# Two layers of a language model: one block instead of three, and the order of expert groups chosen on the chip

**Profiler page.** The page is one execution under the profiler, slowest core; times in us unless marked ns, Lnnn a source line. Parts: engine busy times, 40 slices in busy tenths (PEclk is TensorE's granted clock), DMA queues, the critical chain, the costliest instruction groups (busy, mean ns, idle before and its releaser), DMA issues.

```text
span 1688.3 us, 23762 instructions
## 1 busy us (share of the span) xinstructions
PE 1499.6 (89%) x7290; PEld 1081.1 (64%) x7291; DVE 786.8 (47%) x2520; ACT 589.8 (35%) x1111; POOL 499.8 (30%) x526
## 2 busy tenths in 40 slices
PE   3688879618999999999989999999899999999995
PEld 2577768515665756667656666767576777766773
DVE  4156555510000000000146777878587877735543
ACT  0233333202212122121424435454444534335553
POOL 4456675130000000000333422424142110105565
PEclk8899989858999999999997999999899999989998
DMA  3400110013203221220110211102021002124331
GB/s 134 143 3 28 30 48 19 13 65 116 88 21 102 90 77 51 90 82 21 50 35 29 66 60 38 54 11 63 3 63 32 32 26 88 54 70 135 104 86 48
DMA packets 66862, 99.99 MB, mean 59 GB/s; under 512 B 13064, under 2 KB 51569, under 8 KB 65746
## 3 DMA queue, kind: packets, MB, share of 16 engines
q1 hardware_dynamic: 49282, 62.74, 11.7%
q0 software_dynamic: 17488, 36.10, 6.7%
HBM read 62.71 MB, written 41.07 MB: 61 GB/s over the span
## 4 chain that ended last, share of the span: by engine, by line
PE 66%; DVE 5%; issue 4%; ACT 1%; DMA 1%; POOL 0%; DVEq 0%; POOLq 0%; SPq 0%; ACTq 0%
PE banks L1487 13%; PE banks L1478 13%; PE banks L1293 5%; PE banks L1572 4%; PE banks L1558 4%; PE banks L1305 4%; PE banks L1320 3%; PE banks L1341 3%; PE banks L1322 3%; PE banks L1321 3%; PE banks L1350 2%; PE banks L1381 1%; PE banks L1306 1%; PE banks L345 1%; PE banks L1566 1%
## 5 line engine op out<-in xcount | busy, mean ns | idle before, releaser
L1478 PE MATMUL banks<-lin_xT_area,lin_w_area 128*128 128x512 f32 x512 | 225.5, 598 | 4.7 <-DVE lin_xT_area L2142 3.2
L1487 PE MATMUL banks<-lin_w_area,all_big 128*128 128x256 f32 x1024 | 225.7, 381 | 4.0 <-ACT all_big L1761 3.8
L1487 PEld LDWEIGHTS banks<-lin_w_area,all_big 128*128 128x128 f32 x1024 | 193.2, 190 | 36.0 <-issue 9.5
L1636 ACT ACTIVATE lin_w_area<-banks,all_f_shift,all_f_scale 128x512 f32<-128x512 f32 x128 | 99.4, 777 | 268.0 <-PE banks L1293 267.9
L1761 ACT ACTIVATE all_big<-banks,all_b1T 128x512 f32<-128x512 f32 x128 | 87.6, 687 | 293.9 <-PE banks L1478 293.9
L1478 PEld LDWEIGHTS banks<-lin_xT_area,lin_w_area 128*128 128x128 f32 x512 | 97.5, 192 | 123.4 <-issue 98.5
L450 POOL DMA_INDIRECT early_cat<-in_L_tok_emb_dram,front_row_now x128 | 129.0, 1008 | 85.9 <-issue 55.3
L2146 DVE TENSOR_TENSOR lin_y_area<-banks,lin_b_area 128x256 f32<-128x256 f32 x64 | 27.2, 424 | 245.8 <-PE banks L1487 245.8
L1223 POOL DMA_DIRECT2D out_moe<-lin_y_area x16 | 12.3, 769 | 429.5 <-DVE lin_y_area L2146 429.5
L1899 DVE TENSOR_TENSOR lin_x_area<-banks,all_causal 128x768 f32<-128x768 f32 x128 | 122.1, 954 | 20.9 <-PE banks L1322 9.6
L1305 PEld LDWEIGHTS banks<-lin_w_area 64*128 64x128 f32 x512 | 41.9, 193 | 120.7 <-issue 99.9
(11 more groups left out here) (308 smaller groups left out, 2652.6 us busy)
## 6 DMA issues: line engine op xcount, KB each, us to landing
lin_w_area<-in_L_ffn_W_dram SPq DMA_DIRECT2D x16, 1024.0 KB, 8.9
rows_moe<-early_zeros SPq DMA_DIRECT2D x8, 1024.0 KB, 10.3
lin_x_area<-rows_moe SPq DMA_DIRECT2D x16, 512.0 KB, 3.9
out_moe<-lin_y_area POOLq DMA_DIRECT2D x16, 512.0 KB, 3.4
lin_xn<-rows_moe SPq DMA_DIRECT2D x39, 128.0 KB, 2.1
all_big<-in_L_ffn_expert_w_dram SPq DMA_DIRECT2D x8, 512.0 KB, 7.1
lin_y_area<-all_h SPq DMA_DIRECT2D x8, 512.0 KB
lin_late_area<-in_L_ffn_expert_w_dram SPq DMA_DIRECT2D x8, 512.0 KB, 5.5
```

The costliest lines, as they stand in the source:

```text
L1478: ins = pe.matmul(H_BANKS[n % 2], W1[p][:, k, n * P:(n + 1) * P], mxT[q][:, k, :], start=k == 0, stop=k == DC - 1)
L1487: ins = pe.matmul(Y_BANKS[t % 2][:, 0:D], hT[q][:, k, t * P:(t + 1) * P], W2[p][:, k, :], start=k == 0, stop=k == HC - 1)
L1636: act.activation(ex[u % RING][:], F_BANK, ACT.Exp, scale=c.f_scale[:], bias=c.f_shift[:])\
```

**Starting point.**

| what | value |
|---|---|
| measured, median of 3 runs | 1696.53 us (1692.1 to 1696.71) |
| the profiled execution, its own time and its span | 1689.93 us, 1688.3 us |
| TensorE matmul busy | 1499.6 us, 89% |
| TensorE weight load busy | 1081.1 us, 64% |
| VectorE, ScalarE, GpSimd busy | 786.8, 589.8, 499.8 us (47%, 35%, 30%) |
| DMA | 99.99 MB, mean 59 GB/s |

**Task.**

```python
h = tok(x)                       # 4 embedding tables of 256, 64, 64, 16 columns, projected to 256
h = h + attn0(layernorm(h))      # softmax attention, no heads: (x QK) x^T, then av VO
h = h + ffn0(layernorm(h))       # 8 experts, top 2, 1024 places each: gelu(x W1 + b1) W2 + b2
h = h + attn1(layernorm(h))      # 16 heads, linear attention with random features, chunks of 128
h = h + ffn1(layernorm(h))       # 8 experts, top 1, then a layer norm
```

```python
logits = xf @ Wr + br
topv, topi = top_k(logits, 2)
gates = softmax(topv)
sel = one_hot(topi).sum(1); rank = cumsum(sel, 0) - sel
keep = (sel > 0) & (rank < 1024)
out[e] = gelu(xg[e] @ W1[e] + b1[e]) @ W2[e] + b2[e]      # summed back by token, times its gate
```

**Patch.** All three functions now return one program per engine, and a single block runs them one behind the other. The tiles of set-up and front are cut out of areas that the later stages own. Each unit of the first experts loads the weights that it needs, so an expert's weights are loaded for each of its two groups. VectorE works out, when six pairs are placed, which groups of 512 are already full, and writes an order of the 16 groups in which the first two are full ones. Their rows and weights are loaded while the seventh and eighth pairs are still in the front. The eighth pair's transposes, router and ranks, which stood at the end of the front, stand between the matmuls of the first unit. In the front each half of a pair's gathers has a semaphore of its own, and some PSUM banks change.

```diff
+MOE0_EARLY = 2
...
# setup, vector
-            dve.tensor_copy(ids_f[:], ids[:]).then_inc(ids_float, 1)
-            step(dve.memset(c.zeros[:], 0.0))
+        dve.tensor_copy(ids_f[:], ids[:]).then_inc(ids_float, 1)
...
+        step.run(dve.memset(c.zeros[:], 0.0))
+        dve.wait_ge(consts, 12)
...
# front
-        gathered = sem("gathered")
+    gathered = [sem(f"gathered{p}") for p in two]
...
-        Q, S, E, X = 0, 2, 4, 6
+    Q, S, E, X = (0, 6), 2, 4, (1, 7)
...
# front, gather
-                for i in range(4):
-                    for n in range(PT):
+            for n in range(PT):
+                for i in range(4):
...
-                            bounds_check=CUTS[i + 1] - CUTS[i] - 1, oob_is_err=False).then_inc(gathered, 16)
+                        bounds_check=CUTS[i + 1] - CUTS[i] - 1, oob_is_err=False).then_inc(gathered[n // TT], 16)
...
# front, turn_rows
-                    pe.wait_ge(gathered, (j + 1) * (16 * 4 * PT))
...
+            pe.wait_ge(gathered[p], (j + 1) * (16 * 4 * TT))
...
# front, end of tensor, scalar and vector
-            turn_x2(PAIRS - 1)
-            router(PAIRS - 1)
-            ranks(PAIRS - 1)
+        return turn_x2, router, ranks
...
-            copy_x2(PAIRS - 1)
-            rows_copy(PAIRS - 1)
-            egaps(PAIRS - 1)
+        return copy_x2, rows_copy, egaps
...
+        def order_groups():
+            for g in range(CAP // GROUP):
+                step(dve.tensor_scalar(group_full[:, g * EXP:(g + 1) * EXP], c.base0[:], float((g + 1) * GROUP), None,
+                                       ALU.is_ge))
...
+            step(dve.tensor_scalar(c.group_row[:], group_no[:], float(GROUP), None, ALU.mult))
+            step.run(dve.tensor_scalar(group_at[:], group_no[:], float(EXP), -float(EXP), ALU.is_ge, ALU.mult))
+            step.run(dve.tensor_tensor(c.group_expert[:], group_no[:], group_at[:], ALU.add))
+            dve.sem_inc(order_known, 1)
...
             for j in (PAIRS - 2, PAIRS - 1):
                 maxima(j)
+                if j == PAIRS - 1:
+                    order_groups()
                 choose(j - 1)
                 if j == PAIRS - 2:
                     norm_x(j + 1)
+                else:
+                    between()
                 add_norm(j)
                 place(j - 1)
-            choose(PAIRS - 1)
-            place(PAIRS - 1)
+        return choose, place
...
# middle, sync
-            load_x(group_rows(0, 0, 0), 0)
-            load_w(0, 0)
-            load_x(group_rows(0, 0, 1), 1)
-            load_w(1, 1)
-            with sp.Fori(0, LAST - 1) as j:
-                load_pair(j, LOOP_ORDER, LOOP_ORDER)
...
+        def next_group(u, q):
+            wait_apart(sp, c.passed, m["x_turned"], u + 1)
+            load_x(u + 2, q)
+            wait_apart(sp, c.passed, m["y_ready"], (u + 1) * GT + 1)
+            load_w(u + 2, q)
+
+        sp.wait_ge(c.order_known, 1)
+        sp.wait_ge(c.front["emb_ready"], 2 * PAIRS)
+        load_w(0, 0)
+        sp.wait_ge(c.front_sent, 16 * 2 * PT * (PAIRS - 2))
+        load_x(0, 0)
+        load_x(1, 1)
+        load_w(1, 1)
+        sp.wait_ge(c.front_sent, 16 * 2 * PT * PAIRS)
+        with sp.Fori(0, LAST // 2) as i:
+            for q in two:
+                next_group(i * 2 + q, q)
...
# middle, tensor
+        def last_routing(n):
+            if n == 3:
+                turn_x2_last(PAIRS - 1)
+            elif n == 4:
+                router_last(PAIRS - 1)
+            elif n == 6:
+                ranks_last(PAIRS - 1)
+
+        turn_rows(1, 0, FIRST_X_BANKS)
+        pe.wait_ge(c.front["o_added"], PAIRS)
+        layer1(0, 1, 0, last_routing)
+        turn_rows(1, 1, X_BANKS)
+        layer2(0, 0)
+        layer1(1, 1, 1)
+        turn_rows(2, 0, X_BANKS)
+        layer2(1, 1)
+        with pe.Fori(1, LAST // 2) as i:
+            for q in two:
+                layer1(i * 2 + q, i + 1, q)
+                turn_rows(i + 1 + q, 1 - q, X_BANKS)
+                layer2(i * 2 + q, q)
...
# middle, scalar
+        act.activation(mxT[0][:, 0, :], FIRST_X_BANKS[0], ACT.Copy).then_inc(m["xT_left"], 1)
+        act.activation(mxT[0][:, 1, :], FIRST_X_BANKS[1], ACT.Copy).then_inc(m["xT_right"], 1)
+        act.wait_ge(c.order_known, 1)
+        e = expert_of(0)
+        for k in range(HC):
+            gelu(0, e, k, 0)
+            if k == 3:
+                copy_x2_last(PAIRS - 1)
+        move_right(1, 1)
+        egaps_last(PAIRS - 1)
+        rows_copy_last(PAIRS - 1)
...
# middle, vector
+        choose_last(PAIRS - 1)
+        move_left(1, 1)
+        place_last(PAIRS - 1)
+        add_all_b2(0, 1, 0)
...
# lm_tower
-            setup(nc, c, a)
-            front(nc, c, a)
...
-        middle(nc, c, a)
+        block = ctx.enter_context(nc.Block())
+        @block.tensor
+        def _(pe):
+            set_tensor(pe)
+            tensor(pe, front_tensor(pe))
```

More of the change, by code:

```diff
@@ L132, in scope, with carve, take @@
     return sb, sem
+def carve(area):
+    at = [0]
+    def take(shape, dt=F32):
+        n = 1
+        for k in shape[1:]:
+            n *= k
+        ap = area[0:shape[0], at[0]:at[0] + n]
+        at[0] += n
+        if dt is not F32:
+            ap = ap.bitcast(dt)
+        if len(shape) == 3:
+            ap = ap.rearrange("p (a b) -> p a b", a=shape[1])
+        if len(shape) == 4:
+            ap = ap.rearrange("p (a b c) -> p a b c", a=shape[1], b=shape[2])
+        return ap
+    return take
 def rows(ap):
@@ L138, in rows @@
     return ap.rearrange("(a n) -> a n", a=1).to_broadcast([P, n])
[L142 to L199, removed]
-            dve.tensor_copy(ids_f[:], ids[:]).then_inc(ids_float, 1)
-            step(dve.memset(c.zeros[:], 0.0))
-            dve.wait_ge(turned, 1)
-            step.run(dve.tensor_copy(idt[:], c.bank[7][:, 0:TILES]))
-            for i in range(4):
[L206 to L214, removed]
@@ new lines, in setup, with sync, gpsimd, tensor @@
+def setup(nc, ctx, c, a):
+    _, sem = scope(nc, ctx, "set")
+    ids = c.small([TILES, P], I32)
+    ids_f = c.small([TILES, P])
+    idt = c.small([P, TILES])
+    sel = [c.small([P, 4, TILES]) for n in range(2)]
+    ids_loaded = sem("ids_loaded")
+    ids_float = sem("ids_float")
+    consts = sem("consts")
+    ident_ready = sem("ident_ready")
+    turned = sem("turned")
+    def sync(sp):
+        sp.dma_start(ids[:], a.x.rearrange("b (u p) -> (b u) p", p=P)).then_inc(ids_loaded, 16)
+    def gpsimd(pool):
+        pool.memset(c.ident[:], 0.0).then_inc(consts, 1)
+        pool.memset(c.ones[:], 1.0).then_inc(consts, 1)
+        pool.wait_ge(consts, 2)
+        pool.affine_select(out=c.ident[:], in_=c.ident[:], compare_op=ALU.not_equal, fill=1.0, base=0,
+                           pattern=[[-1, P]], channel_multiplier=1).then_inc(ident_ready, 1)
+        pool.iota(c.iota8[:], [[1, EXP]], base=0, channel_multiplier=0,
+                  allow_small_or_imprecise_dtypes=True).then_inc(consts, 1)
+        pool.iota(c.tile_no[:], [[1, MOE1_TILES]], base=0, channel_multiplier=0,
+                  allow_small_or_imprecise_dtypes=True).then_inc(consts, 1)
+        pool.affine_select(out=c.before[:], in_=c.ones[:], compare_op=ALU.is_gt, fill=0.0, base=0,
+                           pattern=[[1, P]], channel_multiplier=-1).then_inc(consts, 1)
+        for b in (0, 2):
+            pool.affine_select(out=c.causal[:, b, :], in_=c.ones[:], compare_op=ALU.is_ge, fill=0.0, base=0,
+                               pattern=[[1, P]], channel_multiplier=-1).then_inc(consts, 1)
+        pool.tensor_copy(c.causal[:, 1, :], c.ones[:]).then_inc(consts, 1)
+        pool.iota(c.tok[:], [[P, TILES]], base=0, channel_multiplier=1).then_inc(consts, 1)
+        pool.memset(c.tail[:, 0:TOK_AT], 0.0).then_inc(consts, 1)
+        pool.memset(c.tail[:, TOK_AT:WID].bitcast(I32), NOWHERE).then_inc(consts, 1)
+        pool.memset(c.omega[:], 0.0).then_inc(consts, 1)
+        pool.wait_ge(consts, 12)
+    def tensor(pe):
+        pe.wait_ge(ident_ready, 1)
+        pe.wait_ge(ids_float, 1)
+        pe.transpose(c.bank[7][:, 0:TILES], ids_f[:], c.ident[0:TILES, 0:TILES]).then_inc(turned, 1)
+    def vector(dve):
+        step = Steps(dve, sem("dve"), c.passed)
+        step(dve.memset(c.cat[:], 0.0))
+        step(dve.memset(c.proj[:, :, EMB_AT[3] + EMB_D[3]:CAT], 0.0))
+        step(dve.memset(c.base0[:], 0.0))
+        step(dve.memset(c.base1[:], 0.0))
+        dve.wait_ge(ids_loaded, 16)
+        dve.tensor_copy(ids_f[:], ids[:]).then_inc(ids_float, 1)
+        dve.wait_ge(turned, 1)
+        step.run(dve.tensor_copy(idt[:], c.bank[7][:, 0:TILES]))
+        for i in range(4):
+            step(dve.tensor_scalar(sel[0][:, i, :], idt[:], float(CUTS[i]), None, ALU.is_ge))
+            step(dve.tensor_scalar(sel[1][:, i, :], idt[:], float(CUTS[i + 1]), None, ALU.is_lt))
+        step.wait()
+        step.run(dve.tensor_tensor(sel[0][:], sel[0][:], sel[1][:], ALU.mult))
+        for i in range(4):
```

(63 more changed lines are left out.)

3196 lines of the change are left out of this document (1589 added, 1607 removed).

**Effect.** Faster: a run takes 4.3% less time than it did.

The changed kernel takes 1621.42 us (median of 4 runs, 1614.3 to 1628.02) against 1694.32 us of the kernel before beside it: a ratio of 0.957 (95% interval 0.954 to 0.961), 73 us less. The forecast was 1634 us.

The account below looks back on a forecast made before the run. TensorE was taken to set the pace on both sides of the seam, but not in it. Seam 49 plus front 15 less 2 for ordering gives 62 us; 1696.5 - 62 gives 1634 us, range 1614 to 1655.

Parts of the forecast that it names:

- the seam's term: Between the front's last addition and the first expert matmul: of 56.9 us, 8 us given back, so 49 us saved.
- the front's: Waits for gathers in the front, 27.4 us in seven pairs: 15 us saved, less 2 us for ordering groups.
- what the last pair's routing gives back inside the first unit: Last pair's transposes (1.97 us), router (3.58 us), slot wait and a little for ranks, inside layer one: 8 us given back.
- a wait of 1.5 us for slots: Inside layer one, the last pair's transposes wait for slots until 338.29 us: about 1.5 us of wait.
- layer one was to start right behind the last addition: At the seam: with two full groups and weights fetched during the last pair, layer one starts behind the addition at 330.05 us.
- The 9.51 us that the forecast took for the weights' load: First experts' weights, from their issue: 9.51 us, said to fit within one pair.
- the ordering of groups on VectorE: Ordering of the groups on VectorE: costs 2 us, taken off the 15 us gained on gather waits.
- The set-up without a block of its own: The set-up's lost barrier: left unpriced in the forecast.
- The weights loaded for every group: First experts' loop, weights loaded 16 times instead of 8: should stay hidden, 9.51 us a load against 14.07 + 13.73 us.
- The way to a slower kernel: Per-group weight loads don't overlap: 14 x 9.5 = 133 us, less the 62, about 1768 us; chance of slower 0.03.

**Why the prediction was right, and where its terms were off.**

The changed kernel took 1621.4 us where 1634 us was forecast, in a range of 1614 to 1655 us. The main cause is the one that was named: two full groups and their weights are fetched while the last pair is still in the front, and that closes the seam between the front and the first experts. From the last output addition of the front to the first expert matmul it was 56.9 us before and is 2.9 us after. With no group sent ahead, but still in one block and with early weights, the kernel took 1661.5 us, 40 us more. The second cause is the split of the gathers: with the transposes waiting for both halves again the changed kernel took 1643.5 us, 22 us more, and with the split alone the kernel before went from 1691.9 to 1674.9 us. The forecast's sum was 62 us; the medians give 73 us and the traces 75.6 us, so the time lies inside the range, with the seam's term near, the front's too small and 5.7 us in the first experts not foreseen.

**The seam: forecast -49 us, -51 us by the traces; the mechanism as forecast.** By the traces it divides into some 37 us for the two groups that go ahead, 6.7 us for weights that are there, 5.9 us put down to the change of blocks, and about a microsecond left. Two sizes in it were off, and they cancel in part. The larger is what the last pair's routing gives back inside the first unit. 8 us were set aside for it, from its transposes at 1.97 us, its router at 3.58 us and a wait of 1.5 us for slots. But those were lengths from the idle seam, where the granted clock averaged 0.54 of full speed, near the lower of the two levels (1.2 GHz):

```profile
328.30:386.90 58.60, 8.91 (x39) 7.77 (x38) 16.34 (x84) 4.22 (x6) 16.22 (x20) 0.54 0.25 86
```

(The stretch and its length in us, then busy us and count of TensorE's matmuls and weight loads, VectorE, ScalarE and GpSimd, then the granted clock, the DMA share and GB/s.) Between matmuls they run at 1.04 and 1.85 us, and the wait did not come: the matmuls run up to the transposes at 321.35 us without idle time. Layer one of the first unit took 19.3 us with the routing inside, against 16.4 us of the first unit before, and both began at the low clock (0.54 and 0.50 in their first 3.6 to 3.8 us): 2.9 us. The Trainium skill says, in "TensorE: Matmul & The Clock Gate" under "What's actually happening", that the throttled clock is the default and activity releases it; the trace agrees, with 1.97 us for eight transposes in the idle seam and 1.04 us for the same eight between matmuls.

On the other side, layer one was to start right behind the last addition, at no cost, and it started 2.9 us later, because the rows came late and had to be transposed first (chain of waits: start us, us, what):

```profile
298.97 5.96 DMA rows_moe<-lin_late_area
...
305.68 3.81 DMA lin_x_area<-rows_moe
```

The last send of the seventh pair landed 5.96 us after its issue, beside the first unit's weights (331 GB/s from 299 to 304.9 us), where such sends take 2.4 us in the median, and the rows' load was issued 0.7 us behind that landing. The program asks for six pairs only before this load; why the load came no sooner, and whether the weights hold up the send, no run shows. The 9.51 us that the forecast took for the weights' load are those of the bias load (128 KB) issued behind them. From the first weights' issue to that landing it was 10.6 us, which changes nothing here, as no matmul of the changed kernel's first experts waited for weights.

**The front: forecast -13 us, -21 us by the traces; right mechanism, size off.** The forecast counted 15 of the 27.4 us of waits for gathers, and took 2 us back for the ordering of groups on VectorE. The waits fell by 15.6 us, to 11.8 us, so the 15 us for the waits themselves were sized well. The rest was off. The ordering costs nothing that can be seen: with the gathers joined, and the ordering in, the front ended at 329.9 us, against 330.05 us before. And the wait is not all that a late gather costs, because the matmuls behind it are slow as well. Two rows show one pair's first transposes, before and after:

```profile
101.38 1.97 PE L491 MATMUL banks<-all_ident,early_cat 128*128 128x128 f32 x8 [3.14 <-DMA early_cat<-in_L_tok_emb_dram,front_row_now]
```

```profile
92.18 1.04 PE L509 MATMUL banks<-all_ident,lin_w_area 128*128 128x128 f32 x8
```

Behind a wait of 3.14 us the eight transposes take 1.97 us, without a wait 1.04 us. From the first pair's transposes after the norm to the end of the front TensorE was busy 229.7 us in 273.3 before and 226.4 us in 253.9 after:

```profile
55.00:328.30 273.30, 229.72 (x1171) 199.32 (x1171) 135.92 (x645) 94.91 (x192) 151.32 (x162) 0.92 0.10 26
```

```profile
53.50:307.40 253.90, 226.37 (x1172) 198.28 (x1172) 141.84 (x665) 95.14 (x192) 150.26 (x161) 0.93 0.14 40
```

So 16.1 us of the 19.4 us are idle time and 3.3 us are the same matmuls in less time, at a granted clock of 0.93 instead of 0.92. The remaining 1.5 us were gained ahead of it: the first pair's halves are split too, and with the halves joined again those transposes began at 55.29 us, against 53.54 us in the changed kernel.

**The set-up without a block of its own: not priced, worth nothing.** The first gather leaves GpSimd at the same time, here before and then after:

```profile
10.63 1.22 POOL L450 DMA_INDIRECT early_cat<-in_L_tok_emb_dram,front_row_now  x1 [6.12 <-issue]
```

```profile
11.09 1.22 POOL L469 DMA_INDIRECT lin_w_area<-in_L_tok_emb_dram,lin_late_area  x1 [6.52 <-issue]
```

The first weights are turned sooner (TensorE starts on them at 5.20 instead of 13.23 us), and then it waits for gathers all the same; with the gathers' halves joined, the front of the changed kernel was no shorter than before.

**The weights loaded for every group: hidden, as forecast.** The way to a slower kernel was 133 us of exposed loads. The load rose by 18 MB, and TensorE waits for no weights from the first unit's layer one to the last.

**What the forecast did not see: 5.7 us in the loop of the first experts.** The new loop has each unit's transposes between the layers of the unit ahead, and TensorE's waits behind the first unit's layer one fell from 7.3 to 1.2 us. This part took 464.5 us in both kernels with the old loop, the kernel before and the same with the gathers split, and 457.8 to 458.9 us in the four with the new one. No run changes the order of the loop alone.

**What to carry to other kernels.**

Where two stages meet, measure from the last work that the next stage needs for its first piece, not from the end of the stage: here most of the seam went once two pieces that were already complete could start. A transfer that several consumers share should carry a semaphore for each consumer's part; one semaphore for 16 gathers cost this front 21 us. The gathers must also be issued so that one part is complete early, as here the eight of the first half. Price moved work at the clock of the place it moves to, and count with a wait the slow matmuls behind it.

**What the runs showed of the hardware.**

The transfers of the first experts take longer to land in the changed kernel, where there are more of them, at no cost to the time. The rows' loads and the results' stores, from the page of after (KB each, median us from issue to landing):

```profile
lin_x_area<-rows_moe SPq DMA_DIRECT2D x16, 512.0 KB, 9.7
out_moe<-lin_y_area POOLq DMA_DIRECT2D x16, 512.0 KB, 8.9
```

They were 3.9 and 3.4 us before, when this stage moved 64 GB/s instead of 105.

A gather's row is not its landing. In the kernel before, the 16th gather of the first pair is issued at 30.48 us and its row ends at 31.48 us, but TensorE's transposes start at 33.07 us, 1.6 us later. The Trainium skill says so in "Perfetto Trace Analysis", under "DMA Instruction — SWDGE (GPSIMD)": the reported end is that of the descriptors' generation, not of the data's movement. The trace agrees. Sixteen such gathers occupy GpSimd at 1.31 us from one to the next, 21 us a pair, so the first half's eight are through some 10 us before the last (an estimate from that spacing).
